# Gate steps of a recurrent pass: two halves of 256 columns, or one batch of 512 with a shared PSUM bank

## The chip, the cores and the metric

The kernel runs on one core of a Trainium2 chip. The core has TensorE (PE, its weight loads are PEld), VectorE (DVE), ScalarE (ACT), GpSimd (POOL) and SyncE (SP, which only issues DMAs here). The engines run their own instruction streams in order and meet through semaphores. The metric is device time in microseconds for the whole program.

## The reference

The input x is 8 batches of 512 positions with 128 channels, fp32. Four layers follow, each on a layernorm of x and added to x: a windowed attention, a recurrent feed-forward layer, an RWKV-like mixer, and the same recurrent feed-forward layer again. The change concerns the last one. In it the 8 batches play the part of time and the 512 positions are independent:

```
for b in range(8):                      # one step per batch; c is 512 x 128
    ft = sigmoid(x[b] @ wf.T + c @ uf.T + bf)      # forget gate
    it = sigmoid(x[b] @ wi.T + c @ ui.T + bi)      # input gate
    gt = tanh(   x[b] @ wc.T + c @ uc.T + bc)      # candidate
    c  = ft * c + it * gt
h = tanh(x @ wo.T + c_final @ uo.T + bo)           # added to x: the output
```

## The kernel before

Channels lie on the 128 partitions, positions along the free axis, so a batch is one 128x512 tile and one 2 KiB PSUM bank. Sigmoids are computed as tanh of half the argument, with state 2c. The attention fills the span up to about 1200 us and also holds the first feed-forward pass's steps.

What follows it is `mix_and_second_pass` (L1336 on). It is one software pipeline over the batches, written out by hand: `turns()` yields 15 turns, and in turn j the stage of age a works on batch j - a. The stages are: b0 output of the first feed-forward pass; b1 layernorm of the mixer (`norm`); b2 keys, values and running maximum; b3 the mixer's scans and products; b4 ratio, gate and output projection; b5 the residual add; b6 layernorm of the second feed-forward pass (`norm4`); b7 its gate step. A gate step therefore runs in turns 7 to 14; this text calls them steps 0 to 7 and names a turn by the step in it. In the turns of steps 4 to 6 only b6 and b7 (and the end of the mixer) are left, in that of step 7 only b7.

Each engine has its own order of stages within a turn, and that order is what the program text says:

- TensorE: the two centring matmuls (L298), keys and values (L1396, L1397), sums of `norm` (L308, eight matmuls of one column, two for each of four), **first half of the gate step** (inputs L1194, recurrent part L1202), sums of `norm4` (L308), the mixer's gate (L1396), **second half of the gate step**, spreads of both norms (L1325), output projection (L1447).
- ScalarE: exponents, the norms' squares and copies, the diagonal of `norm` (L1320, four instructions), **three tanh of half 0** (L1249), exponents, mixer gate (L1508), the diagonal of `norm4`, **three tanh of half 1**.
- VectorE: a scan (L1572), adds and products up to L1596, the maximum scan and two arguments (L1601 to L1609), guard of `norm4` (L314, waits for its sums), a scan (L1617), **three products of half 0** (L1275, L1278, L1281), the reciprocal (L1624), scale of `norm` (L1331), **three products of half 1**, scale of `norm4` (L1331).
- GpSimd: a product (L1533), an add, a product (L1543), the norms' reciprocal square roots (L319), two more (L1551, L1556).

Both norms live in one bank each (`TurnNorm`); the next batch's centring in the same bank waits until the present one is scaled, so L298 of `norm4` waits for the last VectorE instruction of the turn before. Batch b's normalised input is ready after that scale, and the gate step of the next turn reads it. After the turns come 16 matmuls of 512 columns for h (L1453, L1456), tanh, add and store; batches 6 and 7 of these write the banks that the gate steps used.

A gate step before the change is `GatePass` with `banks=(6, 6)` and `norm=norm4`: both halves of the 512 columns use one pair of banks, forget and input gates side by side in bank 6, the candidate in half of bank 7. So half 1's inputs wait until all three tanh of half 0 are done, and the next step's half 0 waits for half 1's.

Of the kernel before, what the change touches and what calls it, by code (L numbers as in the profile page):

```python
# [22 lines left out]
ALU = mybir.AluOpType  # L23
# [4 lines left out]
B, T = 8, 512  # L28
# [1121 lines left out]
class GatePass:  # L1150
# [5 lines left out]

    def __init__(self, m, ff, tag, state, first=0, early_norm=None, banks=(0, 2), norm=None):


        sem, psum = m["sem"], m["psum"]  # L1160
        self.m, self.ff, self.state, self.first, self.early_norm = m, ff, state, first, early_norm
        self.one_pair = norm is not None

        self.norm = norm or Norm(m, tag + "_norm", lambda b: psum[:, 6 + b % 2, :], lambda b: psum[:, 4 + b % 2, :], 2,
                                 start=first)
        self.z = sem(tag + "_z")
        self.gated = sem(tag + "_gated")
        self.prods = sem(tag + "_products")
        self.stepped = sem(tag + "_stepped")

        self.zbank = [[psum[:, n, 0:self.HALF], psum[:, n, self.HALF:T], psum[:, n + 1, 0:self.HALF]]
                      for n in banks]
# [9 lines left out]
    def inputs(self, pe, b, k):  # L1182
        if b < self.first:
            pe.wait_ge(self.early_norm.scaled, b + 1)
        else:
            pe.wait_ge(self.norm.scaled, b - self.first + 1)
        if self.one_pair:
            if 2 * b + k:
                pe.wait_ge(self.gated, 3 * (2 * b + k))
        elif b:  # L1190
            pe.wait_ge(self.gated, 6 * (b - 1) + 3 * k + 3)
        for g, name in enumerate(("wf", "wi", "wc")):

            pe.matmul(self.zbank[k][g], self.m["col"](name),  # L1194
                      self.m["xn"][:, b, PAD + k * self.HALF:PAD + (k + 1) * self.HALF],
                      start=(g != 1), stop=False, skip_group_check=True)
# [97 lines left out]


class TurnNorm(Norm):

# [36 lines left out]
def mix_and_second_pass(m, ff, out_dram):  # L1334
# [25 lines left out]
    norm, norm4 = norm_in("norm3", 1), norm_in("norm4", 5)  # L1360
    gate_pass = GatePass(m, ff, "ffn2", ff.state2, banks=(6, 6), norm=norm4)
    gate_pass.zbank[1][2] = psum[:, 7, T // 2:]

# [24 lines left out]
    with nc.Block() as block:  # L1388
        @block.tensor
        def _(pe):  # L1390
            def step(b, k):
                gate_pass.inputs(pe, b, k)
                gate_pass.recur(pe, b, k)

            def mixed(bank, n, b):
# [3 lines left out]
            for b0, b1, b2, b3, b4, b5, b6, b7 in turns():  # L1399
# [25 lines left out]
                if b7 is not None:  # L1425
                    step(b7, 0)
                if b6 is not None:
# [7 lines left out]
                if b7 is not None:  # L1435
                    step(b7, 1)
                if b1 is not None:
# [12 lines left out]
            for b in range(B):  # L1450
                if b == 6:
                    pe.wait_ge(gate_pass.gated, 6 * B)
                pe.matmul(psum[:, b, :], col("wo"), xn[:, b, PAD:], start=True, stop=False, skip_group_check=True)  # L1453
            pe.wait_ge(gate_pass.stepped, 2 * B)
            for b in range(B):
# [4 lines left out]
        def _(act):  # L1460
            for b0, b1, b2, b3, b4, b5, b6, b7 in turns():
# [29 lines left out]
                if b7 is not None:  # L1491
                    gate_pass.tanh(act, b7, 0)
                if b2 is not None:
# [17 lines left out]
                if b7 is not None:  # L1511
                    gate_pass.tanh(act, b7, 1)
            for b in range(B):
# [45 lines left out]
        def _(dve):  # L1559
# [8 lines left out]
            for b0, b1, b2, b3, b4, b5, b6, b7 in turns():  # L1568
# [50 lines left out]
                if b7 is not None:  # L1619
                    gate_pass.products(dve, b7, 0)  # L1620
                if b3 is not None:
# [5 lines left out]
                if b7 is not None:  # L1627
                    gate_pass.products(dve, b7, 1)
                if b6 is not None:
# [82 lines left out]
```

## Time and profile before

| | |
|---|---|
| median of 3 runs | 1435.34 us (1434.82 to 1445.29) |
| profiled execution | 1438.44 us, of which the span on the core is 1436.6 us |
| busy over the span | PE 78%, PEld 32%, DVE 82%, ACT 81%, POOL 79% |
| mean granted TensorE clock | 0.916 of 2.4 GHz |
| end of the last instruction of step 7 on PE | 1418.8 us |

The shares are those of the whole span, in which the attention weighs most; for the eight gate steps, which lie between about 1318 and 1419 us, only windows, the timeline and the chain of waits of that stretch say something. The end times of matmuls are modelled, so distances from start to start are used for TensorE.

### The profile page before, as it was taken

What the parts mean: (1) busy time and instruction counts of PE and PEld (TensorE: products, weight loads), DVE (VectorE), ACT (ScalarE), POOL (GpSimd) and SP (SyncE); (2) the same over time, 40 slices, a digit from 0 to 9 for tenths busy, and PEclk for the clock granted to TensorE, in tenths of its full rate; (3) what the DMA queues carried; (4) which work ended last, traced back from release to release, by engine and by line L of the source; (5) the groups of instructions that cost most, each with busy time, mean ns of one, the idle gap of its engine ahead of it and who ended that gap; (6) DMA issues with size and microseconds to landing.
All of it is one profiled execution on the core that took longest, in us unless ns stands there. A gap on an engine that the chain in (4) does not pass through costs nothing. (4 is left out here: it accounts for less than half of the span.)

```text
span 1436.6 us, 21069 instructions
## 1 busy us (share of the span) xinstructions
PE 1120.8 (78%) x8022; PEld 463.7 (32%) x8022; DVE 1174.2 (82%) x1345; ACT 1170.1 (81%) x939; POOL 1140.8 (79%) x602
## 2 busy tenths in 40 slices
PE   6777866697688759876975887598778879778987
PEld 3223201133123313221321233133223767334564
DVE  5666879898989989898989898898999854276963
ACT  1878899999999999999999999999998423355753
POOL 5998999999999999999999999999997001254430
PEclk8889988999889999998999899999979979898999
DMA  2233451144215313511542153126215300000001
GB/s 85 37 63 63 89 125 46 31 102 91 50 35 131 65 43 68 126 47 30 127 95 51 34 126 67 46 42 152 69 25 109 77 10 0 0 1 0 1 1 59
DMA packets 191605, 86.77 MB, mean 60 GB/s; under 512 B 177552, under 2 KB 178576, under 8 KB 188688
## 3 DMA queue, kind: packets, MB, share of 16 engines
q1 hardware_dynamic: 191312, 84.37, 26.4%
q8 instruction: 64, 1.05, 0.3%
q0 software_dynamic: 192, 1.05, 0.3%
q14 instruction: 37, 0.30, 0.1%
HBM read 45.26 MB, written 40.11 MB: 59 GB/s over the span
## 5 line engine op out<-in xcount | busy, mean ns | idle before, releaser
L979 POOL TENSOR_TENSOR diff<-table 128x976 f32<-128x976 f32 (+15 forms) x512 | 1034.1, 2064 | 37.8 <-PE psum L581 24.9
L712 ACT ACTIVATE diff<-diff,posb 128x1952 f32<-128x1952 f32 (+15 forms) x512 | 934.3, 1904 | 20.5 <-DVE diff L878 18.1
L581 PE MATMUL psum<-diff,outw 128*32 128x512 f32 (+15 forms) x4096 | 566.1, 629 | 182.6 <-ACT diff L712 182.1
L878 DVE TENSOR_TENSOR diff<-table,psum 128x976 f32<-128x976 f32 (+15 forms) x512 | 577.5, 1150 | 44.7 <-PE psum L581 44.5
L581 PEld LDWEIGHTS psum<-diff,outw 128*32 128x32 f32 x4096 | 85.0, 112 | 374.5 <-ACT diff L712 346.1
L498 PEld LDWEIGHTS psum<-weights,band 128*128 128x128 f32 x512 | 96.7, 237 | 204.9 <-issue 147.2
L498 PE MATMUL psum<-weights,band 128*128 128x128 f32 x512 | 133.0, 353 | 36.7 <-DVE side L826 26.5
L743 DVE COPY stage<-psum 128x512 f32<-128x512 f32 x128 | 87.7, 685 | 24.8 <-PE psum L581 24.7
L826 DVE COPY side<-psum 128x512 f32<-128x512 f32 x112 | 76.3, 682 | 7.1 <-PE psum L498 7.0
L319 POOL TENSOR_TENSOR diff<-diff,weights 128x4 f32<-128x4 f32 x8 | 8.6, 1086 | 89.5 <-DVE diff L314 89.5
L319 POOL TENSOR_TENSOR band<-band,weights 128x4 f32<-128x4 f32 x16 | 23.1, 1442 | 65.9 <-DVE band L314 65.9
L519 PEld LDWEIGHTS psum<-side,value 128*8 128x8 f32 x2048 | 56.6, 105 | 35.8 <-issue 33.0
L519 PE MATMUL psum<-side,value 128*8 128x64 f32 x2048 | 65.8, 287 | 1.3 <-ACT side L686 1.2
L1249 ACT ACTIVATE diff<-psum,table 128x256 f32<-128x256 f32 x96 | 38.1, 472 | 31.6 <-PE psum L1202 30.9
L542 PE MATMUL psum<-xn,comb 128*128 128x512 f32 x92 | 58.2, 724 | 1.9 <-PEq L181 1.9
L578 PE MATMUL psum<-mask_rows,mask_sel 4*128 4x64 bf16 x128 | 25.9, 202 | 42.9 <-ACT diff L712 42.5
L777 DVE TENSOR_REDUCE stat<-band 128x16 f32<-128x1024 f32 x28 | 55.3, 1976 | 0.0
L1194 PE MATMUL psum<-xn,table 128*128 128x256 f32 x192 | 48.7, 394 | 2.9 <-DVE xn L1331 1.5
L578 PEld LDWEIGHTS psum<-mask_rows,mask_sel 4*128 4x128 bf16 x128 | 11.8, 92 | 111.5 <-ACT diff L712 102.6
L1202 PE MATMUL psum<-diff,table 128*128 128x256 f32 x192 | 47.1, 383 | 0.0
L298 PE MATMUL psum<-residual,weights 128*128 128x512 f32 x64 | 38.3, 702 | 9.7 <-DVE xn L1331 9.7
L314 DVE TENSOR_SCALAR band<-psum 128x4 f32<-128x4 f32 x16 | 2.6, 161 | 49.9 <-PE psum L308 49.9
(153 smaller groups left out, 1204.9 us busy)
## 6 DMA issues: line engine op xcount, KB each, us to landing
logit_scratch<-stage SPq DMA_DIRECT2D x512, 64.0 KB, 2.0
band<-logit_scratch SPq DMA_DIRECT2D x56, 256.0 KB, 5.0
table<-logit_scratch SPq DMA_DIRECT2D x32, 192.0 KB, 3.9
value_scratch<-side SPq DMA_DIRECT2D x64, 64.0 KB, 2.0
residual<-logit_scratch SPq DMA_DIRECT2D x16, 256.0 KB, 4.7
value<-value_scratch SPq DMA_DIRECT2D x8, 512.0 KB, 3.7
xn<-logit_scratch SPq DMA_DIRECT2D x16, 256.0 KB, 4.8
residual<-xT SPq DMA_DIRECT2D x2, 1024.0 KB, 8.0
```

The source lines that it names most:

```text
L498: mm = pe.transpose(turn_ps[:, g % 2, k * 128:(k + 1) * 128], band[:, W - 1 - i:3 * W - 1 - i, i], col("ident"))
L519: mm = pe.matmul(weighed_ps(v, b)[32 * h:32 * h + HS, tc * W:(tc + 1) * W], value[:, b * TC + tc, h * HS:(h + 1) * HS], bandT[:, :, r], st ...
L542: return pe.matmul(bank, comb[:, u % HG, :], xn[:, u // HG * BU + b, PAD:], start=True, stop=True)
L581: mm = pe.matmul(logit_ps[32 * b:32 * b + 32, q % 2, t0:], outw[:, d, :], diff[:, (SLOTS * u + s) % RING, b, t0:], start=False, stop=(d == ...
L712: act.activation(v, v, ACT.Gelu, bias=posb[:, s:s + 1]).then_inc(gelu_done, 1)
L743: dve.tensor_copy(stage[:, q % 2, :], logit_ps[:, q % 2, :]).then_inc(staged, 1)
L777: dve.tensor_reduce(sums[:, i], wpart[:, :, i].rearrange("p w i -> p i w"), AX_X, ALU.add).then_inc(summed, 1)
L826: dve.tensor_copy(flat(bandT[:, 4 * g:4 * g + 4, :]), turn_ps[:, g % 2, :]).then_inc(turned_out, 1)
L878: dve.tensor_tensor(diff[:, n % RING, 0:nb, t0:], table[:, u % 2, 0:nb, PAD + t0 - s:TP - s], own_ps[u % 2][:, :, t0:], ALU.subtract).then ...
L979: pool.tensor_tensor(diff[:, n % RING, nb:, t0:], table[:, u % 2, nb:, PAD + t0 - s:TP - s], table[:, u % 2, nb:, PAD + t0:], ALU.subtract ...
L1194: pe.matmul(self.zbank[k][g], self.m["col"](name), self.m["xn"][:, b, PAD + k * self.HALF:PAD + (k + 1) * self.HALF], start=(g != 1), stop ...
L1202: mm = pe.matmul(self.zbank[k][g], self.ff.rec[g], self.state[b % 2][:, self.half(k)], start=False, stop=True, skip_group_check=True)
```

## The change

`GatePass` is no longer used for the second pass (it stays for the first one, and its code for one pair of banks goes). A new class `WideGates` takes its place. The forget gate has bank 6, the input gate bank 7, each a whole batch of 512 columns. The candidate uses bank 6 again: its input matmul waits until the forget gate's tanh has read the bank. The turn's early place on TensorE now holds the four matmuls of the two gates, its late place the two of the candidate. ScalarE does two tanh of 512 at the early place and one at the late place; VectorE does one product (`keep`) early and the other product and the new state (`update`) late. The core of the diff:

```diff
-    gate_pass = GatePass(m, ff, "ffn2", ff.state2, banks=(6, 6), norm=norm4)
-    gate_pass.zbank[1][2] = psum[:, 7, T // 2:]
+    gates = WideGates(m, ff, "ffn2", ff.state2, norm4, [psum[:, k, :] for k in (6, 7)])
...
+class WideGates:
+        self.m, self.ff, self.state, self.norm, self.bank = m, ff, state, norm, (banks[0], banks[1], banks[0])
...
+    def inputs(self, pe, b, g):
+        if g == 0:
+            pe.wait_ge(self.norm.scaled, b + 1)
+        if g == 2:
+            pe.wait_ge(self.gated, 3 * b + 1)
+        elif b:
+            pe.wait_ge(self.gated, 3 * b - (0 if g == 0 else 1))
+        pe.matmul(self.bank[g], self.m["col"](("wf", "wi", "wc")[g]), self.m["xn"][:, b, PAD:], start=True, stop=False)
+    def recur(self, pe, b, g):
+        if b and g == 0:
+            pe.wait_ge(self.stepped, b)
+        pe.matmul(self.bank[g], self.ff.rec[g], self.state[b % 2], start=False, stop=True).then_inc(self.z, 1)
+    def tanh(self, act, b, g):
+        act.wait_ge(self.z, 3 * b + g + 1)
+        if b and g == 0:
+            act.wait_ge(self.stepped, b)
+        act.activation(self.ff.gates[g], self.bank[g], ACT.Tanh, bias=self.ff.bias[:, g:g + 1],
+                       scale=0.5 if g < 2 else 1.0).then_inc(self.gated, 1)
+    def keep(self, dve, b):
+        dve.wait_ge(self.gated, 3 * b + 1)
+        dve.scalar_tensor_tensor(ff.prod[0], ff.gates[0], 1.0, state[b % 2], ALU.add, ALU.mult).then_inc(self.prods, 1)
+    def update(self, dve, b):
+        dve.wait_ge(self.gated, 3 * b + 3)
+        dve.scalar_tensor_tensor(ff.prod[1], ff.gates[1], 1.0, ff.gates[2], ALU.add, ALU.mult).then_inc(self.prods, 1)
+        dve.wait_ge(self.prods, 2 * b + 2)
+        dve.scalar_tensor_tensor(state[(b + 1) % 2], ff.prod[0], 0.5, ff.prod[1], ALU.mult,
+                                 ALU.add).then_inc(self.stepped, 1)
...
@@ tensor, in a turn
-                    step(b7, 0)
+                    for g in range(2):
+                        gates.inputs(pe, b7, g)
+                    for g in range(2):
+                        gates.recur(pe, b7, g)
...
-                    step(b7, 1)
+                    gates.inputs(pe, b7, 2)
+                    gates.recur(pe, b7, 2)
@@ scalar
-                    gate_pass.tanh(act, b7, 0)
+                    gates.tanh(act, b7, 0)
+                    gates.tanh(act, b7, 1)
...
-                    gate_pass.tanh(act, b7, 1)
+                    gates.tanh(act, b7, 2)
@@ vector
-                    gate_pass.products(dve, b7, 0)
+                    gates.keep(dve, b7)
...
-                    gate_pass.products(dve, b7, 1)
+                    gates.update(dve, b7)
```

The places in the turn's order on each engine stay as they are, and so do the waits of the final 16 matmuls (for all tanh before batch 6, for the last state before L1456).

## Rows read from the trace of the kernel before

**Rows 1.** Windows, step 5: us, busy us (instructions) by engine, granted clock, DMA share, GB/s.

```profile
1392.50:1402.50 10.00, 8.20 (x37) 6.16 (x37) 3.63 (x9) 4.65 (x12) 1.12 (x1) 1.00 0.01 2
```

**Rows 2.** Chain of waits in step 1's turn: start us, us, what.

```profile
1346.48 1.22 DVE side L1617
...
1347.70 0.32 DVE diff L1275
...
1348.81 3.26 DVE band L1624
...
1352.62 0.33 DVE diff L1275
...
1353.75 0.61 DVE xn L1331
```

**Rows 3.** Timeline, VectorE: start us, us, engine line op, tiles, idle before; guards of steps 1 to 3.

```profile
1346.40 0.16 DVE L314 TENSOR_SCALAR band<-psum 128x4 f32<-128x4 f32 x1 [0.15 <-PE psum L308]
...
1362.44 0.16 DVE L314 TENSOR_SCALAR band<-psum 128x4 f32<-128x4 f32 x1 [0.50 <-PE psum L308]
...
1375.15 0.15 DVE L314 TENSOR_SCALAR band<-psum 128x4 f32<-128x4 f32 x1
```

**Rows 4.** Timeline, TensorE: early half and sums in step 1, sums in step 3, output matmuls.

```profile
1342.74 1.54 PE L1194 MATMUL psum<-xn,table 128*128 128x256 f32 x6
...
1345.41 0.95 PE L308 MATMUL psum<-weights,band 128*128 128x1 f32 x8
...
1373.78 0.95 PE L308 MATMUL psum<-weights,band 128*128 128x1 f32 x8
...
1418.82 7.03 PE L1453 MATMUL psum<-xn,table 128*128 128x512 f32 x16
1425.68 7.03 PE L1456 MATMUL psum<-diff,table 128*128 128x512 f32 x16
```

**Rows 5.** Timeline, VectorE: a dependent pair of 512 columns and the next one.

```profile
1357.36 0.68 DVE L1587 TENSOR_TENSOR band<-band 128x512 f32<-128x512 f32 x1
1358.07 0.69 DVE L1590 SCALAR_TENSOR_TENSOR side<-side,band 128x512 f32<-128x512 f32 x1
1358.68 0.69 DVE L1596 SCALAR_TENSOR_TENSOR band<-band 128x512 f32<-128x512 f32 x1
```

**Rows 6.** Groups by line and shape, from 1130 us: a tanh of 512 columns.

```profile
L1478 ACT ACTIVATE table<-psum,weights 128x512 f32<-128x512 f32 x8 | 5.5, 685 | 21.8 <-PE psum L1405 21.8
```

**Rows 7.** Timeline, step 4: diagonal, tanh and products of half 1, scale.

```profile
1388.53 1.28 ACT L1320 ACTIVATE band<-weights,band 128x128 f32<-128x128 f32 x4 [1.42 <-POOL band L319]
...
1389.71 1.18 ACT L1249 ACTIVATE diff<-psum,table 128x256 f32<-128x256 f32 x3
...
1390.93 0.42 DVE L1278 SCALAR_TENSOR_TENSOR diff<-diff 128x256 f32<-128x256 f32 x1 [0.30 <-ACT diff L1249]
...
1391.73 0.68 DVE L1331 TENSOR_TENSOR xn<-xn,psum 128x512 f32<-128x512 f32 x1
```

**Rows 8.** Timeline: GpSimd's product in steps 1 and 2, VectorE's first product in step 2.

```profile
1351.30 1.28 POOL L1533 TENSOR_TENSOR band<-band,side 128x512 f32<-128x512 f32 x1
...
1367.15 1.28 POOL L1533 TENSOR_TENSOR band<-band,side 128x512 f32<-128x512 f32 x1
...
1368.03 0.69 DVE L1275 SCALAR_TENSOR_TENSOR diff<-diff 128x256 f32<-128x256 f32 x1
```

**Rows 9.** Timeline, step 7: inputs of half 0, its tanh, inputs of half 1.

```profile
1412.34 1.56 PE L1194 MATMUL psum<-xn,table 128*128 128x256 f32 x6 [1.49 <-DVE xn L1331]
...
1414.80 1.20 ACT L1249 ACTIVATE diff<-psum,table 128x256 f32<-128x256 f32 x3 [4.03 <-PE psum L1202]
...
1416.15 1.53 PE L1194 MATMUL psum<-xn,table 128*128 128x256 f32 x6 [0.95 <-ACT diff L1249]
```

**Rows 10.** Timeline, TensorE: two pauses and the matmuls that follow them.

```profile
1314.61 1.76 PE L1325 MATMUL psum<-band,weights 128*128 128x512 f32 x2 [3.13 <-ACT band L1320]
...
1370.26 1.10 PE L298 MATMUL psum<-residual,weights 128*128 128x512 f32 x2 [1.73 <-DVE xn L1331]
```

## What the change was predicted to do

> **What bounds the kernel now.** I read the windows of the stretch after the attention first, because the shares of the whole span say nothing about a change that lives in its last 120 us. In a late turn no engine but TensorE is busy for more than half the time, and TensorE has pauses although its clock is granted in full [rows 1]: the limit there is a chain of waits, not an engine. The chain of waits in step 1's turn then names the loop: from the sums of `norm4` to the guard on VectorE, the scan, three products, the reciprocal, scale, three products, the scale of `norm4` [rows 2], and back to TensorE, whose centring waits for that scale [rows 10]. The third view is the guard's own wait: VectorE already idles 0.15 and 0.50 us for those sums in steps 1 and 2 and not at all in step 3 [rows 3]. So whatever TensorE does before the sums of `norm4` is on the path. The sums stand right behind the early half of the gate step [rows 4].
>
> **The change part by part.**
>
> *TensorE, early place.* Out go six matmuls of 256 columns, in come four of 512. From the first input to the sums it is 1345.41 - 1342.74 = 2.67 us now [rows 4]. Eight matmuls of 512 take 1425.68 - 1418.82 = 6.86 us, 0.86 each; four are 3.44, and with the 0.08 that the present block shows above 3 x 0.86 it is 3.52 us. The sums come **0.85 us later**. The guard follows the start of the sums by 0.99 us (1345.41 to 1346.40), so in step 3 it could have run at 1373.78 + 0.99 = 1374.77 but ran at 1375.15: slack 0.38, and 0.85 - 0.38 = 0.47 us come through. In steps 0, 1 and 2 VectorE waits already (step 0 repeats step 1's pattern) and gets all 0.85. The late place gets 0.86 us shorter, so the spreads come when they did; the whole turn's TensorE work is the same.
>
> *The wait on the forget gate's tanh.* It stands before the candidate's input, behind the sums and the mixer's gate matmuls. In steps 0 to 3 those cover it with over 2 us. In steps 4 to 6 only the sums do: forget is through after three matmuls (2.66 us with the start-up), tanh follows 0.23 us later (below) and takes 0.69, with 0.15 us back to TensorE 3.73 us, against 3.52 + 0.80 for the end of the sums. It costs nothing; without the sums as cover it would cost 0.2 us a turn. The wait on the last tanh in front of batch 6 of the final matmuls is covered by ten others, as now.
>
> *VectorE.* A block of three narrow products takes 1348.81 - 1347.70 = 1.11 us early and 1353.75 - 1352.62 = 1.13 late [rows 2]. One wide product takes 0.61 of VectorE's time, a pair of which the second needs the first 0.71 + 0.61 = 1.32 [rows 5]. So `keep` saves 0.50 and `update` costs 0.20: **-0.30 us** per turn in steps 0 to 3.
>
> *GpSimd in the way.* In step 2 the first late product took 0.69 us, while the same shape takes 0.42 elsewhere [rows 7, 8]; it began while GpSimd's L1533 was running and ended 0.29 us after that one did (1368.43). It lost 0.27 of an overlap of 0.40. L1533 follows the guard through root and scan, so it moves by the full 0.85; `update` moves by 0.85 - 0.50 = 0.35 only. In step 2 it would begin at 1368.38, L1533 run until 1369.28: overlap 0.90, loss 0.77 by the same 0.13 less. In step 1, 1352.97 against 1353.43: loss 0.33. In step 0 I take half of that, 0.16. Bounds: nothing, if the order of arrival differs, and the whole 1.28 us of L1533 in each of three steps, 3.8 us. I take 0.16 + 0.33 + 0.77, the values of the nearest row. The Trainium skill (SBUF — State Buffer, section on the two separate sides) says of this pair of engines that a VectorE instruction with two SBUF inputs and a GpSimd instruction hold their common port exclusively, the later one blocking until the first is through. The step 2 row agrees (0.27 us lost); with the rule the sum is +4.5, without any such loss +3.2.
>
> *Steps 4 to 6.* The sums are 0.85 later, VectorE only waits, and root and diagonal follow. From the diagonal's start to the scale it is 1391.73 - 1388.53 = 3.20 us now. Afterwards: 1.18 until ScalarE is free for the candidate's tanh, 0.69 for it [rows 6], 0.04 to VectorE (the last narrow tanh ended at 1390.89), 0.71 + 0.61: 3.23. So +0.88 us each, **+2.64**. That ScalarE has one wide tanh there in place of three narrow ones is eaten by the wide pair on VectorE.
>
> *Step 7.* Now 1418.82 - 1412.34 = 6.48 us from the first input to the output matmuls [rows 4, 9]. The first tanh starts at 1414.80; ten of twelve instructions at 2.67/12 us end at 1414.57, hence the 0.23. Afterwards 2.66 + 0.23 + 0.69 + 0.15 + 0.08 + 2 x 0.86 = 5.53: **-0.95 us**, because half 1's six matmuls no longer stand behind half 0's three tanh.
>
> *The sum.* Step 0: 0.85 - 0.30 + 0.16 = 0.71. Step 1: 0.85 - 0.30 + 0.33 = 0.88. Step 2: the late block there took 1.13 + 0.27 = 1.40, so 0.85 - 0.50 - 0.08 + 0.77 = 1.04. Step 3: 0.47 - 0.30 = 0.17. Steps 4 to 6: 2.64. Step 7: -0.95. Together **+4.5 us**. The profiled execution took 1438.44 us and would take 1442.9; it stood 3.1 us above the median of the runs shown, 1435.34. The number I give is for a median: **1439.8 us**.
>
> **The rivals.**
>
> *Wider is cheaper (faster).* Half as many instructions on ScalarE and VectorE. For it: a narrow product takes 0.42 us and a wide one 0.69 [rows 5, 7], so each pair merged saves 0.15. Against: those savings lie partly off the path, and the sums are on it. If the guard did not come later, the blocks would give -0.30, -0.30, -0.58, -0.30, steps 4 to 6 +0.09, step 7 -0.95: -2.3 us, **1433.0**. The Trainium skill (VectorE: DVE Perf Modes, section on the TRN2 errata) states a fixed extra latency per instruction with an SBUF source and advises 512 elements or more; the rows agree on the fixed part, and by that rule alone the change gains.
>
> *The clock falls (slower).* After a pause of 3.13 us TensorE ran at 1.2 GHz: two instructions took 1.76 us, against 1.10 after a pause of 1.73 us, at 2.4 GHz [rows 10]. The pause before step 3's turn grows by what step 2 loses, to 2.8 us; before the others it stays near 2. The place is the centring of `norm4` and the gate inputs behind it, and it decides once a pause comes near 3 us. A fall doubles about two matmuls, 2 x (0.7 to 0.86) us, some 1.5. One fall makes 1441; one in each of seven turns 4.5 + 10.6 = 15 us, **1450.5**, over 1% slower. Against: turns 4 to 6 pause as often now and keep the full clock [rows 1].
>
> **How the numbers follow.** Forecast with its variants (no or full loss to GpSimd, one fall of the clock): 0.80; its own range is 1436 to 1446, since the runs of before spread from 1434.8 to 1445.3. Gain: 0.12. Clock in most turns: 0.04. The remaining 0.04 is for what no row shows. Range **1433 to 1447**. A change below 1%, 14 us, can't be told from none; both likely cases lie far inside: same 0.94, slower 0.04, faster 0.02.
>
> **What would show it.** Right: the guard of `norm4` waits about 1 us in step 1; step 5's turn lasts 10.8 instead of 9.9 us; step 7 takes 5.5 us; a wide product beside L1533 takes over 0.69 us. Wrong: turns as long as before (then the sums were not on the path), or granted clock below 1 between steps 1 and 7.

## The result, and the profile after

The changed kernel took a median of 1450.61 us over 5 runs (1443.65 to 1454.13), beside 1435.34 us for 5 runs of the kernel before (1426.30 to 1445.29): ratio 1.0096, 95% interval 1.0053 to 1.0139. Timed again with 12 runs beside 23 of before it was 1444.91 against 1433.37 us, ratio 1.0085 [1.0051, 1.0119]. So it is some 12 us slower by the larger sample, where +4.5 was forecast. The profiled execution took 1453.69 us, with a span of 1451.9 us.

The eight gate steps account for this in the trace. A turn is measured from the first centring matmul of `norm4` to the next one (step 0 from its turn's first keys matmul, step 7 from its first input to the first output matmul):

| step | 0 | 1 | 2 | 3 | 4 | 5 | 6 | 7 | sum |
|---|---|---|---|---|---|---|---|---|---|
| before, us | 15.99 | 16.93 | 15.77 | 12.36 | 9.94 | 9.94 | 9.85 | 6.48 | 97.25 |
| after, us | 16.56 | 18.63 | 17.73 | 14.21 | 11.07 | 11.06 | 13.91 | 5.44 | 108.60 |
| difference | +0.57 | +1.70 | +1.96 | +1.85 | +1.13 | +1.12 | +4.06 | -1.04 | **+11.35** |
| forecast | +0.71 | +0.88 | +1.04 | +0.17 | +0.88 | +0.88 | +0.88 | -0.95 | +4.5 |

The same turns by windows, after; columns are those of [rows 1]. The first line is step 1, the last step 7:

```profile
1342.02:1360.65 18.63, 15.76 (x49) 7.78 (x49) 16.16 (x19) 10.83 (x24) 8.66 (x7) 1.00 0.00 0
1360.65:1378.37 17.72, 14.27 (x38) 6.41 (x39) 15.50 (x17) 9.44 (x19) 6.70 (x5) 1.00 0.00 1
1378.37:1392.59 14.22, 12.54 (x31) 5.50 (x31) 11.20 (x14) 4.85 (x10) 4.38 (x3) 0.88 0.00 0
1392.59:1403.65 11.06, 9.12 (x26) 4.14 (x27) 4.63 (x9) 4.30 (x9) 1.39 (x1) 1.00 0.00 1
1403.65:1414.71 11.06, 8.27 (x25) 3.77 (x25) 3.20 (x6) 4.30 (x9) 1.38 (x1) 0.96 0.00 0
1414.71:1428.62 13.91, 11.21 (x25) 4.83 (x25) 2.74 (x5) 4.30 (x9) 1.39 (x1) 0.79 0.00 0
1428.62:1434.06 5.44, 5.44 (x13) 2.30 (x13) 0.69 (x1) 1.37 (x2) 0.00 (x0) 1.00 0.02 3
```

Read the third column from the end first. The granted clock, 1.00 all through this stretch before, is 0.88 in step 3 and 0.79 in step 6: TensorE ran at 1.2 GHz in part of both turns, and the other turns of the same shape (steps 4 and 5) are 2.85 us shorter than step 6. The 0.96 of step 5 belongs to the second of these falls, which begins in the pause that ends that turn. Then the instruction counts: VectorE and ScalarE have fewer and longer instructions, as the diff says.

The forecast's own signs, in VectorE's timeline after (columns as in [rows 3]): the guards of `norm4` in steps 1, 2 and 3.

```profile
1351.70 0.16 DVE L314 TENSOR_SCALAR band<-psum 128x4 f32<-128x4 f32 x1 [0.99 <-PE psum L308]
...
1369.43 0.16 DVE L314 TENSOR_SCALAR band<-psum 128x4 f32<-128x4 f32 x1 [2.12 <-PE psum L308]
...
1385.42 0.16 DVE L314 TENSOR_SCALAR band<-psum 128x4 f32<-128x4 f32 x1 [2.95 <-PE psum L308]
```

The wait in step 1 is 0.99 us where 0.15 stood [rows 3] and "about 1 us" was forecast. In steps 2 and 3 it is far longer. There VectorE comes to the guard some 0.8 us sooner than before, since the scan behind the turn's border (L1615, before L1572) takes 1.21 us where it took 2.00 and 2.09; and in step 3 the sums themselves came late, behind matmuls at half the clock.

TensorE's timeline after: the early place in step 1, then the turns' borders ahead of steps 2, 3, 5, 6 and 7.

```profile
1347.20 1.96 PE L1311 MATMUL psum<-xn,table 128*128 128x512 f32 x4
...
1350.71 0.95 PE L308 MATMUL psum<-weights,band 128*128 128x1 f32 x8
...
1360.65 1.10 PE L298 MATMUL psum<-residual,weights 128*128 128x512 f32 x2 [2.87 <-DVE xn L1374]
...
1378.37 1.10 PE L298 MATMUL psum<-residual,weights 128*128 128x512 f32 x2 [3.28 <-DVE xn L1374]
1379.31 3.24 PE L1311 MATMUL psum<-xn,table 128*128 128x512 f32 x4
...
1403.65 1.10 PE L298 MATMUL psum<-residual,weights 128*128 128x512 f32 x2 [0.73 <-DVE xn L1374]
...
1411.99 1.12 PE L1368 MATMUL psum<-band,weights 128*128 128x512 f32 x2 [1.20 <-ACT band L1363]
1414.71 2.05 PE L298 MATMUL psum<-residual,weights 128*128 128x512 f32 x2 [1.59 <-DVE xn L1374]
1416.55 3.62 PE L1311 MATMUL psum<-xn,table 128*128 128x512 f32 x4
...
1425.99 1.12 PE L1368 MATMUL psum<-band,weights 128*128 128x512 f32 x2 [1.20 <-ACT band L1363]
1428.62 1.98 PE L1311 MATMUL psum<-xn,table 128*128 128x512 f32 x4 [1.50 <-DVE xn L1374]
```

An fp32 matmul of 512 columns shows as two records (so x2 is one matmul). From the first input to the sums it is 1350.71 - 1347.20 = 3.51 us, where the kernel before has 2.67 [rows 4] and 3.52 was forecast. The two records of L298 take 1.10 us after the pause of 3.28 us and the inputs right behind them are slowed (3.24 us, where 1.96 stands in step 1); in step 6 L298 itself takes 2.05 us, after a pause of only 1.59 us and another of 1.20 us ahead of the spread (L1368), with one pair of records between. The pause of 2.87 us ahead of step 2 left the clock at 1.00.

VectorE and GpSimd together, from the whole timeline after in step 1 and step 2: `update` (L1333, L1335) and the scale behind it (L1374) beside GpSimd's two products (L1576 and L1586, in the kernel before L1533 and L1543).

```profile
1356.41 1.28 POOL L1576 TENSOR_TENSOR band<-band,side 128x512 f32<-128x512 f32 x1
...
1357.31 0.92 DVE L1333 SCALAR_TENSOR_TENSOR diff<-diff 128x512 f32<-128x512 f32 x1
1358.08 1.27 POOL L1586 TENSOR_TENSOR band<-band,side 128x512 f32<-128x512 f32 x1 [0.39 <-ACT band L1514]
1358.27 1.63 DVE L1335 SCALAR_TENSOR_TENSOR diff<-diff 128x512 f32<-128x512 f32 x1
...
1359.83 0.67 DVE L1374 TENSOR_TENSOR xn<-xn,psum 128x512 f32<-128x512 f32 x1
...
1373.97 1.28 POOL L1576 TENSOR_TENSOR band<-band,side 128x512 f32<-128x512 f32 x1
...
1374.50 1.30 DVE L1333 SCALAR_TENSOR_TENSOR diff<-diff 128x512 f32<-128x512 f32 x1
...
1375.82 1.26 POOL L1586 TENSOR_TENSOR band<-band,side 128x512 f32<-128x512 f32 x1 [0.57 <-ACT band L1514]
1375.83 1.79 DVE L1335 SCALAR_TENSOR_TENSOR diff<-diff 128x512 f32<-128x512 f32 x1
...
1377.55 0.68 DVE L1374 TENSOR_TENSOR xn<-xn,psum 128x512 f32<-128x512 f32 x1
```

A product that takes 0.68 us elsewhere takes 0.92, 1.63, 1.30 and 1.79 us. Add start and duration: the four end 0.54, 0.55, 0.55 and 0.54 us after the GpSimd product that they overlapped. **Both** products of each turn are hit, by two different GpSimd instructions. The Trainium skill (SBUF — State Buffer, section on the two separate sides) says that the later of such a pair blocks until the first one's whole instruction is through; these four rows agree, since none ends until half a microsecond after its partner.

Step 4 after, from the timeline of all engines:

```profile
1398.02 0.68 DVE L1328 SCALAR_TENSOR_TENSOR diff<-diff 128x512 f32<-128x512 f32 x1
1398.18 1.39 POOL L319 TENSOR_TENSOR band<-band,weights 128x4 f32<-128x4 f32 x1 [8.00 <-DVE band L314]
...
1399.61 1.28 ACT L1363 ACTIVATE band<-weights,band 128x128 f32<-128x128 f32 x4 [1.76 <-POOL band L319]
...
1400.94 1.13 PE L1368 MATMUL psum<-band,weights 128*128 128x512 f32 x2 [1.21 <-ACT band L1363]
...
1402.83 0.68 DVE L1374 TENSOR_TENSOR xn<-xn,psum 128x512 f32<-128x512 f32 x1
```

From the diagonal (L1363) to the scale (L1374) it is 3.22 us, forecast 3.23. But the reciprocal square root ahead of the diagonal (L319) now runs beside the wide `keep` (L1328) and takes 1.39 us. And TensorE has a new pause of 1.21 us ahead of the spread (L1368).

### The profile page after: what moved, and what is told of

It reads as the page before. It is cut to its first block and busy times, and to the rows that moved or that the text cites. A ratio compares the mean times of both kernels' runs of the same rounds, so it can differ in the third digit from the quotient of the medians.

```text
span 1451.9 us, 20814 instructions
## 1 busy us (share of the span) xinstructions
PE 1127.6 (78%) x7926; PEld 446.3 (31%) x7926; DVE 1175.7 (81%) x1321; ACT 1168.4 (80%) x915; POOL 1142.6 (79%) x602
## 3 DMA queue, kind: packets, MB, share of 16 engines
q8 instruction: 63, 1.03, 0.3%
## 5 line engine op out<-in xcount | busy, mean ns | idle before, releaser
L319 POOL TENSOR_TENSOR band<-band,weights 128x4 f32<-128x4 f32 x16 | 23.9, 1492 | 78.9 <-DVE band L314 78.9
L826 DVE COPY side<-psum 128x512 f32<-128x512 f32 x112 | 76.3, 682 | 11.7 <-PE psum L498 11.7
L319 POOL TENSOR_TENSOR diff<-diff,weights 128x4 f32<-128x4 f32 x8 | 8.6, 1086 | 90.3 <-DVE diff L314 90.3
L298 PE MATMUL psum<-residual,weights 128*128 128x512 f32 x64 | 38.2, 700 | 13.4 <-DVE xn L1374 13.4
L755 DVE SCALAR_TENSOR_TENSOR band<-psum,band 128x512 f32<-128x512 f32 x60 | 40.9, 683 | 0.0
L855 DVE COPY side<-psum 128x512 f32<-128x512 f32 x16 | 11.1, 692 | 34.9 <-PE psum L537 34.9
L1363 ACT ACTIVATE band<-weights,band 128x128 f32<-128x128 f32 x64 | 20.4, 390 | 20.5 <-POOL band L319 20.5
```

Source lines behind the costliest of these rows:

```text
L298: pe.matmul(self.x_bank(b), self.m["col"]("centre_w"), self.m["x"][:, b, :], start=True, stop=True).then_inc(self.centred, 1)
L755: dve.scalar_tensor_tensor(t, damage_tanh(v, k), -5.0, bond, ALU.mult, ALU.add).then_inc(combined, 1)
L826: dve.tensor_copy(flat(bandT[:, 4 * g:4 * g + 4, :]), turn_ps[:, g % 2, :]).then_inc(turned_out, 1)
```

## The experiments

The first theory after the result: three causes add up. **Order**: the sums of `norm4` are 0.85 us later in each turn. **Collision**: the wide `update` runs beside GpSimd. **Clock**: the pauses that these make let the clock fall twice. The rival: whatever the pauses are, the wider instructions are dearer by themselves, and the clock only goes along. Turn lengths of all kernels, in us:

| kernel | 0 | 1 | 2 | 3 | 4 | 5 | 6 | 7 | sum | low clock in |
|---|---|---|---|---|---|---|---|---|---|---|
| before | 15.99 | 16.93 | 15.77 | 12.36 | 9.94 | 9.94 | 9.85 | 6.48 | 97.25 | - |
| again | 16.57 | 18.62 | 17.72 | 14.21 | 11.06 | 11.06 | 13.91 | 5.44 | 108.59 | 3, 6 |
| pool_waits | 16.51 | 17.44 | 15.95 | 12.52 | 11.07 | 11.06 | 12.66 | 5.44 | 102.64 | 6 |
| warm | 16.57 | 18.63 | 17.73 | 12.52 | 11.07 | 11.06 | 10.96 | 5.44 | 103.97 | - |
| sums_early | 16.03 | 16.97 | 16.07 | 11.78 | 10.25 | 10.25 | 10.15 | 5.44 | 96.93 | - |
| keep_first | 16.56 | 18.62 | 16.35 | 12.14 | 10.69 | 10.68 | 12.28 | 5.44 | 102.76 | 6 |
| before_late | 16.00 | 17.79 | 16.62 | 12.85 | 10.80 | 10.79 | 10.70 | 6.48 | 102.01 | - |
| before_sums_early | 15.75 | 16.68 | 15.59 | 11.92 | 10.97 | 10.97 | 10.88 | 6.48 | 99.24 | - |
| gate_sums_gate | 16.03 | 16.97 | 16.07 | 11.78 | 10.08 | 10.08 | 9.98 | 5.25 | 96.25 | - |
| three_removed | 15.91 | 17.31 | 15.93 | 12.06 | 10.69 | 10.68 | 10.59 | 5.44 | 98.62 | - |
| two_removed | 15.91 | 16.85 | 15.40 | 12.51 | 10.69 | 10.68 | 12.29 | 5.44 | 99.76 | 6 |

Single whole runs differ by up to 20 us among themselves (23 of before span 1421.59 to 1442.22). As far as profiles show it, that arises ahead of the stretch: in three profiles of the changed kernel the stretch begins at 1325.45, 1319.38 and 1318.75 us, while its length agrees to 0.01 us. So a single run is judged by its turns, and only repeated ones by whole time.

**again**: the changed kernel, unchanged.

> The changed kernel once more, unaltered, for one question: which part of the loss comes back. In the first profile the turns of steps 1 to 6 (centring to centring of the second norm) took 18.63, 17.72, 14.22, 11.06, 11.06 and 13.91 us against 16.93, 15.77, 12.36, 9.94, 9.93 and 9.85 before. If the loss is order and collisions, steps 1, 2, 4 and 5 repeat within 0.3 us. If the extra 1.7 us of step 3 and 2.9 us of step 6 come from the clock falling in a pause, they may stand in other turns or be missing, and step 3 without a fall takes 12.5, step 6 11.1 us.

The falls are in the same two turns and the same places, the sum is 108.59 us. What happens in this stretch is fixed by the program, not chance. (1447.61 us whole, and 1432.63 for one run of the kernel before beside it.)

**pool_waits**: GpSimd's L1576 waits until `update` is through.

```diff
@@ gpsimd, ahead of L1576
+                    if b >= 5:
+                        pool.wait_ge(gates.stepped, b - 4)
```

> Changed kernel, and GpSimd's first product of a turn waits until the gate step of the turn before is finished, so neither of its two products (L1576, L1586) can run beside the update. Theory collision: the update of steps 0, 1 and 2 takes 1.3 us (first product to scale) instead of 1.38, 2.52 and 3.05; the turns of steps 1 and 2 shrink by 1.2 and 1.7 us, to 17.4 and 16.0; the pauses of TensorE before steps 2 and 3 shrink from 2.87 and 3.28 us to about 1.6, and the clock does not fall before step 3. Rival, wide instructions are simply slower there: update stays at 2.5 to 3 us and the turns stay. Rival, GpSimd's products are needed early: the scan L1660 waits and the turns get longer.

From the timeline of all engines, step 1 and the centring ahead of step 3:

```profile
1357.55 0.68 DVE L1333 SCALAR_TENSOR_TENSOR diff<-diff 128x512 f32<-128x512 f32 x1
1358.26 0.69 DVE L1335 SCALAR_TENSOR_TENSOR diff<-diff 128x512 f32<-128x512 f32 x1
...
1359.04 1.27 POOL L1578 TENSOR_TENSOR band<-band,side 128x512 f32<-128x512 f32 x1 [2.35 <-DVE diff L1335]
1359.47 1.92 DVE L1617 TENSOR_TENSOR_SCAN side<-band 128x512 f32<-128x512 f32 x1
...
1375.65 1.10 PE L298 MATMUL psum<-residual,weights 128*128 128x512 f32 x2 [1.50 <-DVE xn L1374]
```

Both products are back at 0.68 us, and steps 1 and 2 are 1.19 and 1.78 us shorter than after. The collision has only moved: the scan behind the turn's border takes 1.92 us, much as in the kernel before (2.00), instead of 1.21. In step 2 the guard still waits 0.99 us for the sums, which covers it. The pause before step 3 is 1.50 instead of 3.28 us, the clock stays up there, and step 3 is 1.69 us shorter. So the collision made the pause, and the pause the first fall; the next run shortens the same pause with the collision left in, and the fall goes as well. Step 6 still falls.

**warm**: an idle matmul (two while the mixer runs) at the end of a turn's TensorE work, which waits for nothing new and whose result is not used.

```diff
@@ tensor, end of a turn
+                if b0 is None and b6 is not None:
+                    pe.wait_ge(h_done, B)
+                    for _ in range(2 if b2 is not None else 1):
+                        pe.matmul(h_ps, col("wo"), xn[:, 0, PAD:], start=True, stop=True)
```

> Changed kernel, with idle matmuls into the free bank 0 at the end of TensorE's turn (two in the turns of steps 1 and 2, one in those of steps 3 to 6), so that the pause before the next centring is shorter; their result is not used. Theory clock: granted clock 1.00 from step 1 to the end, step 3's turn about 12.5 us instead of 14.22 and step 6's 11.1 instead of 13.91, other turns as in the changed kernel or up to 0.3 us longer where the pause was short; 4 to 4.5 us in all. Rival, the long turns 3 and 6 have another cause: they stay.

Windows of warm in steps 3 and 6:

```profile
1377.06:1389.57 12.51, 11.70 (x32) 5.28 (x33) 11.18 (x14) 4.85 (x10) 4.38 (x3) 1.00 0.00 0
...
1411.70:1422.66 10.96, 9.12 (x26) 4.12 (x26) 2.74 (x5) 4.30 (x9) 1.38 (x1) 1.00 0.01 1
```

Full clock in both; the pauses ahead of the centring are 1.56 and 0.73 us there, the one of 1.20 us ahead of the spread of step 5's turn is still there. Steps 3 and 6 are 1.69 and 2.95 us shorter and no other turn moves by more than 0.01 us. The clock's part of the loss is these **4.64 us**, and no more: against the rival, the remaining 6.7 us (103.97 - 97.25) are there at full clock.

**before_late**: the kernel before, with one idle matmul (0.86 us) ahead of the sums of `norm4`. It has the order part of the change and nothing else.

```diff
                 if b7 is not None:
                     step(b7, 0)
+                    if b0 is None and b6 is not None:
+                        pe.wait_ge(h_done, B)
+                        pe.matmul(h_ps, col("wo"), xn[:, 0, PAD:], start=True, stop=True)
                 if b6 is not None:
                     norm4.sums(pe, b6)
```

> Kernel before, narrow gate steps, with one idle matmul of 512 columns (0.86 us, into the free bank 0) between the early half of the gate step and the sums of the second norm in the turns of steps 1 to 6. It brings the delay of the sums without the wide instructions. Theory order: steps 4 to 6 go from 9.94, 9.94, 9.85 to 10.8 us each, steps 1 and 2 from 16.93 and 15.77 by at least 0.86, step 3 by 0.5; 4.5 to 5 us in all. Whether collisions and clock come from the delay or from the wide update: if from the delay, steps 1 and 2 gain more than 1.3 us and step 3 or 6 shows a fall of the clock of 1.5 to 3 us; if from the wide update, steps 1 and 2 stay at 17.8 and 16.7 and the clock stays at 1.00.

Window of before_late in step 6, and GpSimd's product with VectorE's first late product in the timeline of step 1:

```profile
1400.57:1411.27 10.70, 9.16 (x39) 6.40 (x39) 3.13 (x8) 4.64 (x12) 1.12 (x1) 1.00 0.00 0
```

```profile
1346.33 1.28 POOL L1536 TENSOR_TENSOR band<-band,side 128x512 f32<-128x512 f32 x1
...
1347.57 0.41 DVE L1275 SCALAR_TENSOR_TENSOR diff<-diff 128x256 f32<-128x256 f32 x1
```

Steps 1 to 6 are longer by 0.86, 0.85, 0.49, 0.86, 0.85 and 0.85 us: **+4.76 us** in all. The delay comes through whole wherever VectorE already waited, and by 0.49 in step 3, where a slack of 0.38 us was forecast. The narrow products and GpSimd's move together: the first late one takes 0.41 us in step 1 and 0.68 in step 2, as it did before (0.41 and 0.69), and the clock holds. So the delay alone brings neither a new collision nor a fall; those come with the wide instructions and their places.

**sums_early**: the changed kernel with the sums of `norm4` between the gates' inputs and their recurrent matmuls, two matmuls of 512 columns in front of them instead of four.

```diff
                     for g in range(2):
                         gates.inputs(pe, b7, g)
-                    for g in range(2):
-                        gates.recur(pe, b7, g)
                 if b6 is not None:
                     norm4.sums(pe, b6)
+                if b7 is not None:
+                    for g in range(2):
+                        gates.recur(pe, b7, g)
```

> Changed kernel, with the sums of the second norm between the input matmuls and the recurrent matmuls of the early place instead of behind all four. Theory order: the guard comes 1.7 us earlier on TensorE's side; in steps 4 and 5 the turn goes from 11.06 to about 9.5 us (also under the 9.94 of before), as the chain from sums to scale starts 1.7 us earlier; in steps 0 to 3 the guard's wait of 1.0 to 2.9 us falls to at most 1.2 us and the turns lose 0.85 to 1.0 us each. Rival, the sums are covered by VectorE anyway: the turns stay within 0.2 us.

It gives back 11.7 us in the turns (96.93 against 108.60) and the clock holds; both products of `update` take 0.69 us in steps 0 to 2, so none of them meets GpSimd. Steps 0 to 3 gain 0.53, 1.66, 1.66 and 2.44 us, where 0.85 to 1.0 each was expected; in steps 1 to 3 collision and fall go with the delay. Timed, as **sums_early_timed**:

> The changed kernel with the sums between input and recurrent matmuls, for its time: its eight steps took 96.9 us in the first look against 97.25 before and 108.6 in the changed kernel, so a ratio to the kernel before of 1.000, within the spread of runs, where the changed kernel had 1.0096. If the loss of the changed kernel lay outside the eight steps, the ratio stays near 1.01.

1435.85 us over 12 runs, ratio to before 0.9996 [0.9969, 1.0024]: the kernel before can't be told from it. Steps 4 and 5 take 10.25 us, not the expected 9.5; GpSimd and ScalarE in the timeline of step 4 of sums_early:

```profile
1389.26 1.02 POOL L319 TENSOR_TENSOR band<-band,weights 128x4 f32<-128x4 f32 x1 [6.46 <-DVE band L314]
...
1390.85 0.69 ACT L1322 ACTIVATE diff<-psum,table 128x512 f32<-128x512 f32 x1 [0.17 <-PE psum L1316]
1391.43 1.26 ACT L1363 ACTIVATE band<-weights,band 128x128 f32<-128x128 f32 x4
```

The root is through at 1390.28 us, and the diagonal starts at 1391.43: ScalarE is at the input gate's tanh. The limit has changed hands from the sums to ScalarE's order.

**before_sums_early**: the same move in the kernel before, a control for whether the sums' place was simply bad all along.

```diff
-                    step(b7, 0)
+                    gate_pass.inputs(pe, b7, 0)
                 if b6 is not None:
                     norm4.sums(pe, b6)
+                if b7 is not None:
+                    gate_pass.recur(pe, b7, 0)
```

> Kernel before, narrow gate steps, with the sums of the second norm between the input matmuls and the recurrent matmuls of the early half, so 1.3 us earlier. Theory order: steps 4 to 6 go from 9.9 to 8.7 us each; in steps 0 to 2 the guard's wait of 0.15 to 0.5 us goes and VectorE is the limit; the eight steps take 92.5 to 93.5 us instead of 97.25. Rival, the sums were covered before and only the change made them late: 97 us. Of the whole time that is 0.3%, below what rounds can tell.

Steps 0 to 3 gain 0.24, 0.25, 0.18 and 0.44 us, but steps 4 to 6 lose 1.03 each: 99.24 us in all, not the 92.5 to 93.5 expected, and 1439.05 us over 12 runs, ratio 1.0022 [0.9993, 1.0051]. TensorE and ScalarE in step 4:

```profile
1376.91 1.05 PE L308 MATMUL psum<-weights,band 128*128 128x1 f32 x8
1377.82 1.54 PE L1202 MATMUL psum<-diff,table 128*128 128x256 f32 x6
1378.97 1.21 ACT L1249 ACTIVATE diff<-psum,table 128x256 f32<-128x256 f32 x3 [2.11 <-PE psum L1202]
...
1380.32 1.53 PE L1194 MATMUL psum<-xn,table 128*128 128x256 f32 x6 [0.95 <-ACT diff L1249]
```

With halves in one pair of banks, what is moved behind the sums delays half 0's tanh, and half 1's inputs wait for that. The sums' place was right for the halves and is wrong for whole batches.

**keep_first**: in the changed kernel, `keep` ahead of the guard on VectorE.

```diff
@@ vector
+                if b7 is not None:
+                    gates.keep(dve, b7)
                 if b6 is not None:
                     norm4.guard(dve, b6)
...
-                if b7 is not None:
-                    gates.keep(dve, b7)
```

> Changed kernel, with VectorE's early product (keep) ahead of the guard of the second norm instead of behind the scan. Theory: in the changed kernel GpSimd's root runs beside this product and takes 1.39 instead of 1.13 us; put first, it does not, and steps 4 and 5 go from 11.06 to 10.8 us. In steps 0 to 3 VectorE waits 1 to 3 us for the guard anyway, so the product there becomes free and the reciprocal comes 0.6 us earlier: turns of steps 0 and 3 shorter by 0.6; those of steps 1 and 2 between 0.6 shorter and unchanged, as the update then meets GpSimd's first product (L1576) for longer. Rival, the root is slow for another reason: it stays at 1.39 and steps 4 and 5 at 11.06.

Step 4 in the timeline:

```profile
1389.46 0.69 DVE L1328 SCALAR_TENSOR_TENSOR diff<-diff 128x512 f32<-128x512 f32 x1 [2.65 <-ACT diff L1322]
...
1390.63 1.02 POOL L319 TENSOR_TENSOR band<-band,weights 128x4 f32<-128x4 f32 x1 [7.62 <-DVE band L314]
```

Off the root's back, `keep` leaves it 1.02 us instead of 1.39, and the turn is 10.69 instead of 11.07 us, the same 0.37. In steps 0 and 1 nothing is gained (16.56, 18.62): there `update` comes earlier and meets GpSimd for longer. Step 2 gains 1.38 us, more than the 0.6 expected: there `update` starts 0.07 us ahead of L1576, its first product takes 0.67 us, and GpSimd's takes 1.73 instead of 1.28. With that the pause ahead of step 3 is 1.90 instead of 3.28 us and the clock stays up there.

**three_removed** (keep_first, warm and pool_waits together) and **two_removed** (the same without warm): do the causes add up?

> Changed kernel with the three other costs taken out together and the order of the matmuls left: GpSimd waits for the update, idle matmuls fill the pauses, the early product stands ahead of the guard. If the parts add up, what is left over the kernel before is the 0.85 us by which the sums come later, less what the early product no longer costs: steps 0 to 3 15.9, 16.9, 15.4, 12.1, steps 4 to 6 10.7, step 7 5.44, together 97.5 to 98.5 us, against 108.6. If a cost has been overlooked, it stays above 100.

> The changed kernel with GpSimd waiting for the update and the early product ahead of the guard, without the idle matmuls, which had TensorE busy without a pause in steps 1 and 2 when all three were together (17.31 and 15.93 us). Theory: steps 1 and 2 fall to 16.85 and 15.4 (17.44 and 15.95 less the 0.59 of the early product), steps 4 and 5 stay at 10.69, step 3 at 12.1 without a fall of the clock; step 6 10.6, or 12.3 if the clock still falls there; together 97 us without a fall, 98.7 with one. Rival, the idle matmuls were not the limit: 17.3 and 15.9 again.

Not quite in either. three_removed has full clock and 98.62 us, but steps 1 and 2 missed their mark (17.31 and 15.93 us): the idle matmuls themselves had come onto the path. The chain of waits in its step 1 goes from the idle matmuls (L1493) to the centring (L298) with no pause between:

```profile
1355.63 1.72 PE psum L1493 x4
1357.34 0.86 PE psum L298 x2
```

Without them, in two_removed, steps 1 and 2 take 16.85 and 15.40 us, shorter than before (16.93, 15.77). Steps 4 and 5 take 10.69 and 10.68, where narrow steps with the same delay take 10.80 and 10.79 (before_late). So once GpSimd is out of its way the wide step is no dearer by itself, which settles the rival. But step 3 took 12.51 us instead of 12.1, and step 6 fell again (12.29). In step 3 VectorE is the limit, since its guard waits for nothing: GpSimd's held-back products run behind the turn's border now, and the scan and a product there (L1617, L1627) take 1.92 and 1.11 us, against 1.69 and 0.68 in keep_first, where the guard waits 0.17 us for the sums and the turn takes 12.14.

**gate_sums_gate**: forget gate, sums, input gate.

```diff
                 if b7 is not None:
-                    for g in range(2):
-                        gates.inputs(pe, b7, g)
+                    gates.inputs(pe, b7, 0)
+                    gates.recur(pe, b7, 0)
                 if b6 is not None:
                     norm4.sums(pe, b6)
                 if b7 is not None:
-                    for g in range(2):
-                        gates.recur(pe, b7, g)
+                    gates.inputs(pe, b7, 1)
+                    gates.recur(pe, b7, 1)
```

> Changed kernel with the early place as forget gate (input, recurrent), sums of the second norm, input gate (input, recurrent). The sums stand where they stood with the sums between inputs and recurrent matmuls (16.03, 16.97, 16.07, 11.78, 10.25, 10.25, 10.15, 5.44 us, together 96.95), but the forget gate's tanh comes 1.7 us earlier. Theory: the early product no longer waits for that tanh (0.38 us in steps 0 to 2), and the candidate's matmuls start after the input gate's instead of after the tanh; steps 4 to 6 about 10.0, steps 0 to 3 down by 0.2 to 0.4 each, together 94.5 to 95.5 us, less than the 97.25 of the kernel before. Rival: the tanh was not the limit there, 97 us. In whole runs the ratio to before is 0.998 to 1.000, within the interval.

The shortest stretch of all, 96.25 us, 1.0 us below before, but not the 94.5 to 95.5 expected: steps 0 to 3 are as in sums_early to 0.01 us, so the early product's wait for the forget gate's tanh was not on the path there. Over 12 runs 1435.41 us, ratio 1.0025 [0.9993, 1.0057]. One microsecond of 1435 is below what these runs can tell.

**after_timed** is the changed kernel beside it.

> The changed kernel against the kernel before, for the size of the loss in whole runs. The eight steps took 11.35 us more in both profiles of it (108.6 against 97.25), which is 0.8% of the time. If all of the loss lies there, the ratio comes out near 1.008. Rival, the change also costs something in the attention, which ended 5.9 us later in its first profile: then the ratio is 1.012 or more.

1444.91 us, 11.54 above before (the interval goes from 7 to 17 us), and 108.60 us in its turns, 11.35 above. Behind the turns both kernels take 17.8 us to the end of the span, and in this profile the stretch begins at 1318.75 us, earlier than the 1321.57 of the kernel before. So the turns account for the difference, as far as these runs can tell.

## Why the prediction was wrong

The direction was right, and so was the mechanism by which the later sums lengthen the turns; the sum was 6.85 us short, because the rival "the clock falls" was given one variant fall of 1.5 us and 0.04 for more, and because the collision term was too small. The 11.35 us of the turns alone, on the median of before, would have made 1446.7 us, just inside the stated range of 1433 to 1447; the first five runs stood 4 us above that, the larger sample at 1444.91. And that the measured 1450.61 is the rival's 1450.5 is chance: the rival had seven falls of 1.5 us, the trace has two and a larger collision. By its steps:

- *TensorE, early place: sums 0.85 us later.* Right: 3.51 us from input to sums, and before_late, which has only this, shows +0.86, +0.85, +0.49 in steps 1 to 3 and +0.86, +0.85, +0.85 in steps 4 to 6.
- *VectorE, -0.30 us per turn.* Right: pool_waits, with the collision gone, shows +0.51, +0.18 and +0.16 us in steps 1 to 3 against before; the terms without collision were 0.55, 0.27 and 0.17.
- *GpSimd in the way, 0.33 + 0.77.* **Failed in size.** From the first product's start to the scale's start it took 2.52 us in step 1 and 3.05 in step 2, where a pair alone takes 1.32 [rows 5]: 1.20 and 1.73 lost. pool_waits removed 1.19 and 1.78. The collision that was costed came out near: the first product lost 0.24 and 0.62 us. What the sum did not have is GpSimd's second product (L1586). It starts 1.7 to 1.9 us behind the first and catches the second half of the pair, which the first collision has pushed into it: 0.95 and 1.11 us. In the kernel before, this product (L1543) fell on the scan behind the turn's border, in step 2:

```profile
1354.26 2.00 DVE L1572 TENSOR_TENSOR_SCAN side<-band 128x512 f32<-128x512 f32 x1
```

- *The clock falls.* **The failed step.** "One fall some 1.5 us" was near for step 3 (1.69). It came because the pause before it became 3.28 us, not the forecast 2.8, through the mis-sized collision; ahead of step 2, where the forecast was near 2, a pause of 2.87 us left the clock up. That turns 4 to 6 "pause as often now and keep the full clock" counted the pauses of the old order. The one ahead of step 6's centring is an old one: 1.59 us, and 1.58 before (the line below), since step 5's turn has no output projection any more. What is new is the pause of 1.20 us ahead of the spread: the candidate's two matmuls end before the diagonal is ready, where before half 1's inputs and recurrent part filled that place. Either alone did not do it: the old one is there in before_late (1.56) and sums_early (1.76), and in gate_sums_gate (1.59, behind one of 0.22), the new one with a shorter centring pause in step 5 (1.21 and 0.73) and in warm (1.20 and 0.73), all at full clock, and so were 0.96 and 1.61 us with 3.7 us of matmuls between them (before_sums_early); both together fell in every kernel that has them ahead of step 6 (after and its repeats, pool_waits, keep_first and two_removed, the last two with 0.82 and 0.83 in place of 1.20). That fall cost 2.95 us. Together 4.64, which warm returned.

```profile
1402.49 1.10 PE L298 MATMUL psum<-residual,weights 128*128 128x512 f32 x2 [1.58 <-DVE xn L1331]
```

- *Steps 4 to 6, +0.88 each.* +1.13 and +1.12 without a fall. The 0.24 more is the root beside the wide `keep`, which was costed at nothing: 1.39 us, where the kernel before has

```profile
1387.37 1.13 POOL L319 TENSOR_TENSOR band<-band,weights 128x4 f32<-128x4 f32 x1 [7.29 <-DVE band L314]
```

  and keep_first has 1.02.
- *Step 7, -0.95.* -1.04. *Step 0, +0.71.* +0.57. The waits costed at nothing (the forget gate's tanh ahead of the candidate's input) show in no turn.

Of the 6.85 us between 11.35 and the forecast's 4.5, the clock is 4.64, the collisions 1.8 (1.20 + 1.73 - 0.33 - 0.77), the root 0.7 (three turns); the rest, -0.3, lies mostly in steps 0 and 7.

The rival "wider is cheaper" was half right: with the sums moved forward (gate_sums_gate) the turns with wide steps gain 1.0 us, not the 2.3 worked out for sums that don't move, and whole runs can't tell it. The Trainium skill (VectorE: DVE Perf Modes, section on the TRN2 errata) advises long instructions. The single instruction agrees (0.68 us for 512 columns, twice 0.42 for two of 256), and steps 1 and 2 of two_removed are shorter than before (16.85 and 15.40 us against 16.93 and 15.77), though there `keep` had also been moved off the path.

**Open**: ahead of step 7 both pauses stand too (1.20 and 1.50 us, in the timeline after), and there the clock stayed up: the four records of L1311 take 1.98 us, against 1.96 in step 1. So the two pauses together are what the second fall always had before it, not shown to be enough for one. Whether the 0.09 us between 1.50 and 1.59 decides, or that TensorE had come out of a fall in that same turn, no run tells; other lengths of these pauses were not tried.

## What to carry to other kernels

When narrow instructions become wide ones, ask what stands behind each block on its own engine: the work of both blocks may be the same, yet whoever waits behind the first block pays the whole difference, and the place of the work behind should be chosen anew. A wide two-input VectorE product beside a busy GpSimd must be checked against every GpSimd instruction that it can meet after being delayed, not only the first. After reordering, list TensorE's pauses in the new order, and those that follow each other together: here the two falls of the clock cost as much as the reordering itself.

## What the runs showed of the hardware

- The reciprocal on VectorE (one input in SBUF) takes 3.33 to 3.35 us in all eight turns that have it, with two of GpSimd's products beside it in step 1; two-input products and scans stretch when they start behind one of GpSimd's products: 0.68 to 1.79 us, 1.21 to 2.09 (the scan in the kernel before, ahead of step 3).
- It goes the other way too: GpSimd's root of 128x4 takes 1.02 us alone (keep_first, step 4), 1.39 when it starts behind a VectorE product of 512 columns (after, step 4).
- TensorE's clock fell to 1.2 GHz not only after one pause of 3.28 us but also around two of 1.20 and 1.59 us with one pair of matmuls between, and at the same places in three profiles.
